# Transformer block with cross-attention and routed experts: expert biases added on VectorE, norms on ScalarE, new instruction orders, the last four chunks as one group of 23 tiles

## The chip, the cores and the metric

The kernel runs on one core of a Trainium2 chip. That core has TensorE (PE in the rows: the matrix array), VectorE (DVE), ScalarE (ACT), GpSimd (POOL), SyncE (SP, which only issues DMAs here), on-chip SBUF and PSUM, and 16 DMA engines to HBM. Each engine runs its own instruction stream in order, and streams meet through semaphores. The metric is device time in microseconds (us) of one execution; lower is better.

## What is computed

Tokens are 128 sequences of 64, with 128 features. In short:

```
x = x + tanh(g_xattn) * xattn(layernorm(x), ctx, ctx, mask)      # 16 heads of 8
x = x + tanh(g_ffn)   * ffn(layernorm(x))
ffn(x): scores = softmax(x @ gate_w.T); the two best of 8 experts per token, weights w_k
        y = sum over k of (w2[e] silu(w1[e] (w_k x) + b1[e]) + b2[e]) * (w3[e] (w_k x) + b3[e])
        z = (silu(x @ sw1.T) * (x @ sw2.T)) @ sw3.T              # shared, 256 wide
        return y + z
```

All four attention biases and the expert biases b1, b2, b3 are non-zero. Arithmetic is float32.

## The kernel before

The 8192 tokens are 16 chunks of 512. Every chunk goes through norm, queries, keys, values, scores, softmax, probabilities times values, output projection, second norm, gate and the shared network. Then GpSimd scatters each token's row, scaled by its two expert weights, into a buffer in HBM that is sorted by expert (`xbin`). Once a **group** of chunks is scattered, its rows are worked off in **tiles** of 256 rows of one expert: `tile_x` (two transposes), `tile_up` (w1 and w3), `tile_down` (w2). The product of the two branches goes to `ybin` in HBM, GpSimd gathers the two rows of each token back (`gather`), and VectorE adds them to the residual (`combine`), which SyncE stores.

A group of n chunks needs 4n + 7 tiles, since every expert's rows are rounded up to whole tiles. The groups are 4, 4, 4, 3 and 1 chunks: 23 + 23 + 23 + 19 + 11 = 99 tiles.

The order of work is written out by hand, as one function `step(s)` for each engine. In step s the chunks s+2 (front: norm, queries, keys, values), s+1 (scores), s (probabilities, output projection), s-1 (second norm, gate, shared network) and s-2 (ranks and scatter) are in work at once, and six tile slots (ten from step 16 on) stand between them. Tiles begin in step 6. So steps 0 to 5 have no tiles, 6 to 13 have a full load, and 17 to 20 have little but tiles.

Biases b2 and b3 are added on TensorE: `bias_rows` (line 1142) is a matmul of 16 rows that opens the accumulation, two of them per tile. ScalarE copies the w3 branch out of PSUM (line 604), and VectorE multiplies it with the w2 branch (line 905). Both norms run on VectorE (lines 750 and 781), after GpSimd's reciprocal root (lines 408 and 410). PSUM bank TB is shared by the transposes and the w2 branch, bank TA by w1 and w3.

The lines by which the prediction names work are, before: 989 transposes of probabilities, 1003 probabilities times values, 1022 output projection, 1062 and 1070 scores, 1081 transposes of the second norm, 1089 gate, 1124 last matmuls of the shared network (z); 1135, 1153, 1156, 1167 the tile's transposes, w1, w3, w2; 448 the scatter and 460 the gather on GpSimd.

Of the kernel before, what the change touches and what calls it, by code (L numbers as in the profile page):

```python
# [17 lines left out]
E = 8  # L18
# [18 lines left out]
GROUPS = [(0, 4), (4, 8), (8, 12), (12, 15), (15, 16)]  # L37
# [9 lines left out]
WROW = 3 * P + 1  # L47
# [3 lines left out]
LAST_STEP = NC + 9  # L51


def slots(s):

    return 6 if s < NC else 10


def first_slot(s):

    return sum(slots(k) for k in range(s)) if s >= 0 else slots(0) * s
# [13 lines left out]
def step_of(q):  # L75

    return next(s for s in range(LAST_STEP) if first_slot(s + 1) > q)

COMBINE_AT = {}
_s = 0
for _g, (_a, _b) in enumerate(GROUPS):
    _s = max(_s, step_of(SLOT_OF[FIRST_TILE[_g] + NT[_g] - 1] + 2) + 1)
    for _c in range(_a, _b):
        while len(COMBINE_AT.get(_s, [])) >= (1 if _s < NC else 2):
            _s += 1
        COMBINE_AT.setdefault(_s, []).append(_c)
STEPS = max(max(COMBINE_AT), step_of(LAST_SLOT + 2)) + 2
PARTS = 13  # L90
RING = 4

# [10 lines left out]
C_EVEN = C_TILE + NTMAX  # L103
C_ODD = C_EVEN + 1
C_WHICH = C_ODD + 1
C_END = C_WHICH + 1

# [26 lines left out]
def build(nc, x, ctxT, mask, g_x, g_f, wqT, wkT, wvT, woT, bq, bk, bv, bo, gateT, wcat, b32,  # L134
          sw1T, sw2T, sw3T, consts, out):
    with ExitStack() as ctx:
# [22 lines left out]
        b32_s, b32_t = sb("b32_s", [2 * E, 2, D]), sb("b32_t", [2 * E, 2, D])  # L159
        b32_h, b32_r = sb("b32_h", [2 * E, 2, D], F32R), sb("b32_r", [2 * E, 2, D], F32R)  # L160
# [17 lines left out]
        rs1, rs2 = sb("rs1", [P, CT]), sb("rs2", [P, CT])  # L178
        xn1, xn2 = sb("xn1", [P, CT, D]), sb("xn2", [P, 2, CT, D])
# [3 lines left out]
        vexp = sb("vexp", [P, 3, CB, G, PR * J * VW])  # L183
        smax = sb("smax", [P, 2, PR * G])
        pr = sb("pr", [P, 2, CB, G, PR * S])
# [22 lines left out]
        which = sb("which", [2 * E, len(GROUPS), NTMAX], F32R)  # L208
# [3 lines left out]
        wt = sb("wt", [P, RING, WROW])  # L212
        xr = sb("xr", [P, RING, TP, D])
        xc = sb("xc", [P, 3, T])
        hb = sb("hb", [P, 2, T])
        x3 = sb("x3", [P, 2, T])
# [6 lines left out]
        s_shared, s_b32 = sem("shared_weights_loaded"), sem("expert_biases_loaded")  # L223
# [4 lines left out]
        a_b32h = sem("act_bias_high")  # L228
# [6 lines left out]
        s_xr, s_wt = ([sem(f"{n}{k}") for k in range(RING)] for n in ("tile_rows_loaded", "tile_weights_loaded"))  # L235
# [4 lines left out]
        s_xs = sem("pool_rows_scaled")  # L240
# [7 lines left out]
        a_sa, a_xc, a_h, a_x3 = (sem(n) for n in ("act_shared", "act_tile_xT", "act_tile_h", "act_tile_x3"))  # L248
# [6 lines left out]
        v_prod, v_comb = sem("dve_tile_prod"), sem("dve_rows_added")  # L255
# [22 lines left out]
        def w1(t):  # L278

            return wt[:, t % RING, 0:P]  # L280

        def w3(t):

            return wt[:, t % RING, P:2 * P]

        def w2(t):

            return wt[:, t % RING, 2 * P:3 * P]

        def b1(t):  # L290

            return wt[:, t % RING, 3 * P:3 * P + 1]
# [16 lines left out]
        combined = [c for s in sorted(COMBINE_AT) for c in COMBINE_AT[s]]  # L309

        @block.sync
        def _(sp):
# [28 lines left out]
            def tile_load(t):  # L341
# [10 lines left out]
                wrow = sp.value_load(table[0:1, g, 1, j:j + 1], min_val=0, max_val=(E - 1) * P)  # L352
                if t >= RING:
                    sp.wait_ge(p_x2, t - RING + 1)
                sp.dma_start(wt[:, t % RING, :], wcat[bass.ds(wrow, P), :]).then_inc(s_wt[t % RING], 16)

            def tile_store(t):
                g = tile_group(t)
                j = t - FIRST_TILE[g]
                sp.wait_ge(v_prod, t + 1)  # L360
# [3 lines left out]
            def slot(q):  # L364
                if q - 2 in TILE_AT:
                    tile_store(TILE_AT[q - 2])
                if q + 2 in TILE_AT:
# [954 lines left out]
```

## Time and profile before

| | |
|---|---|
| median of 3 runs | 1107.55 us (1107.16 to 1110.38) |
| profiled execution, device time | 1106.32 us |
| its span, first to last instruction | 1104.5 us |
| TensorE matmuls busy | 862.9 us (78%) |
| VectorE / ScalarE / GpSimd busy | 465.8 / 445.9 / 347.8 us |
| mean granted TensorE clock | 0.789 of full |

Durations below come from the one profiled execution, 1.8 us of which lie outside its span. TensorE is busy the longest. It has two clocks, 2.4 and 1.2 GHz, shown as a granted clock of 1.00 and 0.50, so a stage is read by how long it lasts, how long the engine stood idle in it, and at which clock it worked. Busy time over the whole span tells little here, since the stages differ: filling, steps without tiles, steps with tiles, tiles alone, and the last gathers.

### The profile page before, as it was taken

To read this page: it belongs to the slowest core of one execution; us is meant where nothing else is said; L and a number is where in the kernel's file an instruction comes from. 1 tells how busy PE (TensorE), PEld (TensorE's weight loads), DVE (VectorE), ACT (ScalarE), POOL (GpSimd) and SP (SyncE) were. 2 spreads that over 40 slices of the span, in tenths; PEclk is the share of its full clock that TensorE was granted. 3 is DMA by queue.
4 is the path that set the end of the run, shared out by engine and by line. 5 is a ranking of instruction groups with operands and counts; after the bars stand their busy time and mean duration, and the time that the engine had idled before them with its cause. 6 is when DMAs were issued, how large, how long until landed. Compare 5 with 4: busy or idle time off the path is not lost.

```text
span 1104.5 us, 19617 instructions
## 1 busy us (share of the span) xinstructions
PE 862.9 (78%) x7018; PEld 630.3 (57%) x7018; DVE 465.8 (42%) x1429; ACT 445.9 (40%) x782; POOL 347.8 (31%) x380
## 2 busy tenths in 40 slices
PE   2578887777797979788989898789787888888900
PEld 1356665565575757557666666566565555556600
DVE  2545566566544444455444454544334240101011
ACT  2155654464463545435445454453433422222200
POOL 2000144233131313131325252424244535203265
PEclk9989888888897888968898989888787965555555
DMA  2115533502131313122323132223232535333322
GB/s 76 47 32 204 191 118 136 210 23 62 51 105 46 106 35 100 52 69 67 91 70 105 57 105 66 78 65 90 70 106 70 155 109 148 102 95 103 110 76 67
DMA packets 99745, 101.32 MB, mean 92 GB/s; under 512 B 11568, under 2 KB 78144, under 8 KB 99648
## 3 DMA queue, kind: packets, MB, share of 16 engines
q1 hardware_dynamic: 81248, 63.93, 19.9%
q0 software_dynamic: 8192, 16.79, 5.1%
q10 hardware_dynamic: 10208, 19.33, 4.7%
q8 instruction: 57, 0.93, 0.4%
q14 instruction: 40, 0.33, 0.1%
HBM read 55.58 MB, written 44.43 MB: 91 GB/s over the span
## 4 chain that ended last, share of the span: by engine, by line
PE 66%; DVE 16%; ACT 7%; issue 6%; POOL 3%; DMA 1%; SPq 0%; ACTq 0%; POOLq 0%; DVEq 0%
PE ps L1167 7%; PE ps L1156 7%; PE ps L1142 7%; PE ps L1153 6%; PE ps L1070 6%; PE ps L1003 6%; PE ps L989 4%; PE ps L1114 3%; PE ps L1135 3%; PE ps L1124 3%; POOL yg L460 3%; DVE xn L781 2%; PE ps L1118 2%; ACT qexp L542 2%; PE ps L1062 2%
## 5 line engine op out<-in xcount | busy, mean ns | idle before, releaser
L448 POOL DMA_INDIRECT xbin<-xs,idx x128 | 125.1, 977 | 217.7 <-DVE idx L828 183.3
L905 DVE TENSOR_TENSOR yr<-ps,x 128x256 f32<-128x256 f32 x99 | 42.0, 424 | 335.4 <-PE ps L1167 333.8
L460 POOL DMA_INDIRECT yg<-ybin,idy x128 | 125.1, 977 | 143.1 <-DVE part L898 106.9
L601 ACT ACTIVATE hb<-ps,wt 128x256 f32<-128x256 f32 x99 | 46.9, 474 | 199.2 <-PE ps L1156 199.1
L408 POOL TENSOR_TENSOR ve<-mv,eps_s 128x4 f32<-128x4 f32 x32 | 6.4, 201 | 346.7 <-DVE mv L736 346.7
L872 DVE TENSOR_REDUCE smax<-ps 128x8 f32<-128x512 f32 x128 | 87.1, 680 | 65.9 <-PE ps L1070 65.9
L989 PE MATMUL ps<-cst,pr 128*128 128x128 f32 x512 | 90.4, 305 | 21.8 <-ACT prT L520 21.8
L520 ACT ACTIVATE prT<-ps 128x512 f32<-128x512 f32 x128 | 76.4, 597 | 74.1 <-PE ps L989 73.1
L1070 PEld LDWEIGHTS ps<-kexp,qexp 64*128 64x128 f32 x1024 | 97.2, 262 | 3.8
L1070 PE MATMUL ps<-kexp,qexp 64*128 64x128 f32 x1024 | 96.2, 348 | 0.0
L989 PEld LDWEIGHTS ps<-cst,pr 128*128 128x128 f32 x512 | 67.4, 158 | 45.8 <-issue 25.4
L1156 PE MATMUL ps<-wt,xc 128*128 128x128 f32 x396 | 91.9, 369 | 0.0
L1142 PE MATMUL ps<-b_r,which 16*128 16x256 f32 x198 | 91.2, 461 | 0.6 <-DVE yr L905 0.6
L1167 PE MATMUL ps<-wt,hb 128*128 128x128 f32 x396 | 91.4, 367 | 0.0
L877 DVE TENSOR_TENSOR pr<-ps,smax 128x512 f32<-128x512 f32 x128 | 88.5, 691 | 4.4
L595 ACT ACTIVATE xc<-ps 128x256 f32<-128x256 f32 x99 | 38.1, 384 | 128.3 <-PE ps L1135 128.2
L1153 PE MATMUL ps<-xc,wt 128*128 128x256 f32 x198 | 85.0, 522 | 0.0
L1142 PEld LDWEIGHTS ps<-b_r,which 16*128 16x128 f32 x198 | 44.1, 223 | 64.9 <-issue 58.3
L1156 PEld LDWEIGHTS ps<-wt,xc 128*128 128x128 f32 x396 | 68.7, 246 | 16.7 <-issue 9.2
L1167 PEld LDWEIGHTS ps<-wt,hb 128*128 128x128 f32 x396 | 68.3, 244 | 16.7 <-issue 9.2
L1135 PE MATMUL ps<-cst,xr 128*128 128x128 f32 x198 | 51.3, 351 | 27.6 <-DVE yr L905 25.0
L1003 PEld LDWEIGHTS ps<-vexp,prT 128*64 128x64 f32 x2048 | 62.3, 138 | 17.5 <-issue 9.5
(126 smaller groups left out, 1304.6 us busy)
## 6 DMA issues: line engine op xcount, KB each, us to landing
wt<-in_wcat SPq DMA_DIRECT2D x99, 192.5 KB, 2.4
xbin<-zero ACTq DMA_DIRECT2D x8, 2304.0 KB, 11.7
xr<-xbin SPq DMA_DIRECT2D x99, 128.0 KB, 2.1
ybin<-yr SPq DMA_DIRECT2D x99, 128.0 KB, 1.8
xin<-in_x SPq DMA_DIRECT2D x16, 256.0 KB, 2.7
cT<-in_ctxT SPq DMA_DIRECT2D x16, 256.0 KB, 2.8
part<-in_x SPq DMA_DIRECT2D x16, 256.0 KB, 2.8
out<-part SPq DMA_DIRECT2D x16, 256.0 KB, 2.9
```

What stands on the lines that cost most here:

```text
L448: pool.indirect_dma_start(out=xbin[GROUP_OF[r] % 2], out_offset=bass.IndirectOffsetOnAxis(ap=idx[:, r, k, i:i + 1], axis=0), in_=xs[:, k, ...
L460: pool.indirect_dma_start(out=yg[:, combined.index(c) % 2, k, i, :], out_offset=None, in_=ybin[GROUP_OF[c]], in_offset=bass.IndirectOffset ...
L872: dve.reduce_max(smax[:, r, :], s4, AX.X).then_inc(v_max, 1)
L877: dve.tensor_tensor(part_of, s4.rearrange("q (b a) k -> q b a k", b=2), bc(smax[:, r, :].rearrange("q (b a) -> q b a", b=2), 3, S), ALU.su ...
L989: last = pe.transpose(ps[:, PTB, g * P:g * P + P], pr[:, n % 2, b, g, :], ident)
L1003: last = pe.matmul(ps[S * j:S * j + S, PVB, col:col + w], prT[:, one, g, S * j:S * j + S], vexp[:, n % 3, BURST * i + one, g, w * j:w * j ...
L1070: last = pe.matmul(o[:, b % 2, :, pair, :], qexp[S * r:S * r + S, m % 2, b, 2 * pair:2 * pair + 2, :].rearrange("f m q -> f (m q)"), kexp[ ...
L1135: last = pe.transpose(ps[:, TB, P * i:P * i + P], xr[:, t % RING, i, :], ident)
L1142: pe.matmul(o.rearrange("p (a d) -> p a d", a=TP), which[:, g, j:j + 1].broadcast_to([2 * E, P]), bc(b32_r[:, k, :], 1, TP), start=True, s ...
L1153: pe.matmul(ps[:, TA, 0:T], w1(t), xc[:, t % 3, :], start=True, stop=True)
L1156: last = pe.matmul(ps[:, TA, T + P * i:T + P * i + P], xc[:, t % 3, P * i:P * i + P], w3(t), start=False, stop=(i == TP - 1))
L1167: last = pe.matmul(ps[:, TB, T + P * i:T + P * i + P], hb[:, t % 2, P * i:P * i + P], w2(t), start=False, stop=(i == TP - 1))
```

## The change

1. **Groups.** 4, 4, 4 and 4 chunks, so 92 tiles. Six slots in every step.
2. **Biases.** `bias_rows` and its tables are gone. The weights of a tile carry b3 and b2 spread over the partitions (641 columns for 385, six buffers for four). One VectorE instruction adds both biases to both branches out of PSUM (`tile_x3_x2`, 128x512), and GpSimd multiplies the branches (`tile_out`, 128x256). ScalarE's copy of the w3 branch is gone. Bank TB holds w3 and w2 now, bank TA the transposes and w1; w3 has moved from `tile_up` to `tile_down`.
3. **Norms.** VectorE only forms minus mean times reciprocal root (128x4), and ScalarE applies scale and offset, four activations of 128x128 for each norm.
4. **tanh(g_ffn)** is applied in `combine` and not to the w3 branch.
5. **Orders.** All `step` functions are laid anew, with chunks s, s-1, s-2 and s-3 in work in step s and tiles one chunk earlier. The gate no longer waits for the row indices of the chunk before (`v_idx`); the front's transposes do. There is one buffer less of probabilities and of values. Of the last six chunks, four gather into the freed probabilities' buffer, so that 32 gathers don't wait for `combine`.

```diff
-GROUPS = [(0, 4), (4, 8), (8, 12), (12, 15), (15, 16)]
+GROUPS = [(0, 4), (4, 8), (8, 12), (12, 16)]
...
-    _q = max(_q, first_slot(_b + 2) + 1)
+    _q = max(_q, SLOTS * (_b + 3) + FIRST_SLOT)
...
+            def tile_out(t):
+                pool.wait_ge(v_x32, t + 1)
+                if t >= 3:
+                    pool.wait_ge(*stored(t - 3))
+                pool.tensor_tensor(yr[:, t % 3, :, :], x32[:, t % 2, 0, :, :], x32[:, t % 2, 1, :, :], ALU.mult).then_inc(s_mul, 1)
...
+            def ln2(d):
+                act.wait_ge(v_nm2, d + 1)
...
+                for i in range(CT):
+                    last = act.activation(xn2[:, d % 2, i, :], part[:, d % PARTS, i, :], ACT.Identity,
+                                          bias=nm2[:, i:i + 1], scale=rs2[:, i:i + 1])
...
-                if t >= 2:
-                    act.wait_ge(v_prod, t - 1)
-                act.activation(x3[:, t % 2, :], ps[:, TA, T:2 * T], ACT.Copy, scale=tgf[:, 0:1]).then_inc(a_x3, 1)
...
+            def tile_x3_x2(t):
                 dve.wait_ge(p_x2, t + 1)
...
+                if t >= 2:
+                    dve.wait_ge(s_mul, t - 1)
+                dve.tensor_tensor(x32[:, t % 2, :, :, :], ps[:, TB, :].rearrange("p (k a d) -> p k a d", k=2, a=TP), b32(t),
+                                  ALU.add).then_inc(v_x32, 1)
...
             def gate(d):
                 pe.wait_ge(a_x2t, d + 1)
-                if d:
-                    pe.wait_ge(v_idx, d)
...
+            def tile_down(t):
+                pe.wait_ge(a_h, t + 1)
+                if t:
+                    pe.wait_ge(v_x32, t)
                 for i in range(TP):
-                    last = pe.matmul(ps[:, TA, T + P * i:T + P * i + P], xc[:, t % 3, P * i:P * i + P], w3(t), start=False,
-                                     stop=(i == TP - 1))
...
+                    pe.matmul(ps[:, TB, P * i:P * i + P], xc[:, t % 4, P * i:P * i + P], w3(t), start=True, stop=True)
```

Three places show what the orders do. First TensorE in a step with tiles, from the output projection to the transposes of the second norm. Before:

```order
L1022 MATMUL ps<-wo_s,oT 64x128 x16
L989 MATMUL ps<-cst,pr 128x128 x4
L1135 MATMUL ps<-cst,xr 128x128 x2
L989 MATMUL ps<-cst,pr 128x128 x4
L1153 MATMUL ps<-xc,wt 128x256
L1142 MATMUL ps<-b_r,which 128x256
L1156 MATMUL ps<-wt,xc 128x128 x2
L1142 MATMUL ps<-b_r,which 128x256
L1167 MATMUL ps<-wt,hb 128x128 x2
L1135 MATMUL ps<-cst,xr 128x128 x2
L989 MATMUL ps<-cst,pr 128x128 x4
L1081 MATMUL ps<-cst,xn 128x128 x4
```

The same place in the changed kernel, where line 1076 is the output projection, 1037 the transposes of probabilities, 1121 and 1129 scores, 1106 values, 1204 a tile's transposes, 1220 and 1222 w3 and w2, 1051 probabilities times values:

```order
L1076 MATMUL ps<-wo_s,oT 64x128 x16
L1204 MATMUL ps<-cst,xr 128x128 x2
L1037 MATMUL ps<-cst,pr 128x128 x4
L1121 MATMUL ps<-mkneg,idupq_bf 128x512 x2
L1129 MATMUL ps<-kexp,qexp 128x2x64 x8
L1037 MATMUL ps<-cst,pr 128x128 x4
L1106 MATMUL ps<-wv_s,cT 64x64 x16
L1220 MATMUL ps<-wt,xc 128x128 x2
L1222 MATMUL ps<-wt,hb 128x128 x2
L1051 MATMUL ps<-vexp,prT 64x18 x32
L1037 MATMUL ps<-cst,pr 128x128 x4
L1121 MATMUL ps<-mkneg,idupq_bf 128x512 x2
```

Two score groups, the values and one probabilities-times-values now follow the projection, where one tile and three transposes did; the second norm's transposes come after them. Second, GpSimd in a step with tiles, before and then in the changed kernel, where line 495 is the gather, 503 `tile_out`, 464 the scaling of the rows and 476 the scatter:

```order
L408 TENSOR_TENSOR ve<-mv,eps_s 128x4
L410 TENSOR_TENSOR rs<-ve,pow_s 128x4
L438 TENSOR_TENSOR xs<-xn,top 128x512 x2
L460 DMA yg<-ybin,idy 128x128 x4
L448 DMA xbin<-xs,idx 18432x128 x8
```

```order
L457 TENSOR_TENSOR part<-part,bo_s 128x512
L495 DMA yg<-ybin,idy 128x128 x4
L503 TENSOR_TENSOR yr<-x 128x256 x2
L495 DMA yg<-ybin,idy 128x128 x2
L464 TENSOR_TENSOR xs<-xn,top 128x512 x2
L503 TENSOR_TENSOR yr<-x 128x256 x2
L476 DMA xbin<-xs,idx 18432x128 x8
L503 TENSOR_TENSOR yr<-x 128x256 x2
L495 DMA yg<-ybin,idy 128x128 x2
```

Six tile products per step stand in pairs between GpSimd's scatters and gathers. Third, TensorE in a step that has tiles alone, before (one tile's period) and in the changed kernel (most of a step, where line 1213 is w1):

```order
L1135 MATMUL ps<-cst,xr 128x128 x2
L1153 MATMUL ps<-xc,wt 128x256
L1142 MATMUL ps<-b_r,which 128x256
L1156 MATMUL ps<-wt,xc 128x128 x2
L1142 MATMUL ps<-b_r,which 128x256
L1167 MATMUL ps<-wt,hb 128x128 x2
```

```order
L1204 MATMUL ps<-cst,xr 128x128 x4
L1220 MATMUL ps<-wt,xc 128x128 x2
L1222 MATMUL ps<-wt,hb 128x128 x2
L1204 MATMUL ps<-cst,xr 128x128 x2
L1213 MATMUL ps<-xc,wt 128x256 x2
L1204 MATMUL ps<-cst,xr 128x128 x2
L1213 MATMUL ps<-xc,wt 128x256
L1220 MATMUL ps<-wt,xc 128x128 x2
L1222 MATMUL ps<-wt,hb 128x128 x2
L1220 MATMUL ps<-wt,xc 128x128 x2
L1222 MATMUL ps<-wt,hb 128x128 x2
L1213 MATMUL ps<-xc,wt 128x256
```

The fixed turn of transpose, up and down has become a pattern of six tiles in which equal pieces of neighbouring tiles stand side by side.

## Rows read from the trace of the kernel before

**Rows 1.** Busy time by stage: window, length, engines' busy time (instructions), granted clock, DMA.

```profile
190.00:228.00 38.00, 30.17 (x353) 23.08 (x354) 23.70 (x74) 20.76 (x32) 14.02 (x17) 0.87 0.46 161
605.20:659.80 54.60, 47.12 (x439) 35.19 (x438) 26.92 (x82) 27.27 (x49) 21.14 (x23) 0.91 0.27 81
893.00:1052.00 159.00, 140.77 (x409) 94.73 (x409) 24.09 (x69) 35.12 (x86) 46.52 (x48) 0.50 0.38 109
```

**Rows 2.** The chain that ended last, at z, once per step: start, duration, work.

```profile
191.35 1.78 PE ps L1124 x16
...
228.88 1.78 PE ps L1124 x16
...
272.49 1.78 PE ps L1124 x16
...
605.19 1.79 PE ps L1124 x16
...
659.74 1.79 PE ps L1124 x16
...
770.95 1.79 PE ps L1124 x16
...
879.96 1.79 PE ps L1124 x16
```

**Rows 3.** The longest wait of TensorE in the step from 605.2 to 659.8.

```profile
PE ps L1081 <- DVE xn L781: 2.7, 1, 2.7
```

**Rows 4.** Timeline of TensorE at full clock: start, duration, line, work, count.

```profile
429.85 0.38 PE L1142 MATMUL ps<-b_r,which 16*128 16x256 f32 x1
430.16 0.71 PE L1167 MATMUL ps<-wt,hb 128*128 128x128 f32 x4
```

**Rows 5.** Timeline of one tile's period in the tile-only stage, at half clock.

```profile
1030.21 0.66 PE L1135 MATMUL ps<-cst,xr 128*128 128x128 f32 x2 [0.61 <-DVE yr L905]
...
1030.66 1.06 PE L1153 MATMUL ps<-xc,wt 128*128 128x256 f32 x2
1030.90 0.38 ACT L595 ACTIVATE xc<-ps 128x256 f32<-128x256 f32 x1 [2.09 <-PE ps L1135]
...
1031.65 0.58 PE L1142 MATMUL ps<-b_r,which 16*128 16x256 f32 x1
...
1032.16 1.22 PE L1156 MATMUL ps<-wt,xc 128*128 128x128 f32 x4
...
1033.42 0.47 ACT L601 ACTIVATE hb<-ps,wt 128x256 f32<-128x256 f32 x1 [2.13 <-PE ps L1156]
...
1033.82 1.22 PE L1167 MATMUL ps<-wt,hb 128*128 128x128 f32 x4
1035.08 0.42 DVE L905 TENSOR_TENSOR yr<-ps,x 128x256 f32<-128x256 f32 x1 [5.01 <-PE ps L1167]
...
1035.65 0.66 PE L1135 MATMUL ps<-cst,xr 128*128 128x128 f32 x2 [0.61 <-DVE yr L905]
```

**Rows 6.** Groups by line: shapes, count, busy us, mean ns, idle before it.

```profile
L448 POOL DMA_INDIRECT xbin<-xs,idx x128 | 125.1, 977 | 217.7 <-DVE idx L828 183.3 <-issue 34.4
...
L769 DVE TENSOR_TENSOR part<-ps,part 128x512 f32<-128x512 f32 x16 | 11.1, 691 | 64.6 <-PE ps L1022 64.6
```

**Rows 7.** VectorE's second norm (duration ns min/median/max) and GpSimd's scaling of rows.

```profile
L781 DVE TENSOR_SCALAR xn<-part,mv,rs x64: 331/339/1085, 93.6 to 838.2; 128x128 f32<-128x128 f32 x64
...
619.87 2.05 POOL L438 TENSOR_TENSOR xs<-xn,top 128x512 f32<-128x512 f32 x2 [2.69 <-DVE top L802]
```

**Rows 8.** The last tile's product on VectorE, and the first of the last 32 gathers.

```profile
1052.44 0.42 DVE L905 TENSOR_TENSOR yr<-ps,x 128x256 f32<-128x256 f32 x1 [1.88 <-PE ps L1167]
...
1054.96 1.37 POOL L460 DMA_INDIRECT yg<-ybin,idy  x1 [24.43 <-DVE part L898]
```

**Rows 9.** The start: first softmax maximum, first and last output projection.

```profile
36.32 0.67 DVE L872 TENSOR_REDUCE smax<-ps 128x8 f32<-128x512 f32 x1
...
L1022 PE MATMUL ps<-wo_s,oT x512: 272/273/459, 88.2 to 831.2; 128*64 128x128 f32 x171
```

More of the change, by code:

```diff
@@ L46 @@
 GROUP_OF = [g for g, (a, b) in enumerate(GROUPS) for _ in range(a, b)]
[L47 to L61, printed above, removed]
+WROW = 5 * P + 1
+SLOTS = 6
 TILE_AT = {}
@@ L387, in _ @@
-            load_x(0)
-            load_ctx(0)
-            load_mask(0)
-            load_x(1)
+            step(-1)
             for dst, src in back_loads:
                 sp.dma_start(dst, src).then_inc(s_back, 16)
-            for s in range(-2, STEPS):
+            for s in range(STEPS):
                 step(s)
@@ L495, in _ @@
             pool.wait_ge(s_pset, 8)
-            rstd1(1)
-            for s in range(-1, STEPS):
+            for s in range(STEPS):
                 step(s)
@@ new lines, in step @@
+            def step(s):
+                c0, c1, c2, c3, q = s, s - 1, s - 2, s - 3, SLOTS * s
+                if live(c3):
+                    top_two(c3)
+                if live(c0):
+                    stats1(c0)
+                if q - 7 in TILE_AT:
+                    tile_x3_x2(TILE_AT[q - 7])
+                if live(c3):
+                    route(c3)
+                    shared(c3, 0)
+                if live(c0):
+                    offset1(c0)
+                if q - 6 in TILE_AT:
+                    tile_x3_x2(TILE_AT[q - 6])
+                if live(c3):
+                    rows(c3)
+                    if c3 + 1 == GROUPS[GROUP_OF[c3]][1]:
+                        tile_table(GROUP_OF[c3])
+                        result_rows(GROUP_OF[c3])
+                if live(c1):
+                    scores(c1, 2, 0)
+                if live(c2):
+                    norm(c2, 1)
+                if live(c3):
+                    shared(c3, 1)
+                if live(c1):
+                    scores(c1, 2, 1)
+                if q - 5 in TILE_AT:
+                    tile_x3_x2(TILE_AT[q - 5])
+                for c in COMBINE_AT.get(s - 2, []):
+                    combine(c)
+                if live(c1):
+                    scores(c1, 3, 0)
+                if live(c3):
+                    z_add(c3)
+                if q - 4 in TILE_AT:
+                    tile_x3_x2(TILE_AT[q - 4])
+                if live(c1):
+                    scores(c1, 3, 1)
+                if live(c2):
+                    residual(c2)
+                if live(c0):
+                    scores(c0, 0, 0)
+                    scores(c0, 0, 1)
+                if live(c2):
+                    offset2(c2)
+                if q - 3 in TILE_AT:
+                    tile_x3_x2(TILE_AT[q - 3])
+                if live(c1):
+                    norm(c1, 0)
+                if live(c0):
+                    scores(c0, 1, 0)
+                    scores(c0, 1, 1)
+                if live(c2):
+                    gate_max(c2)
+                if q - 2 in TILE_AT:
+                    tile_x3_x2(TILE_AT[q - 2])
@@ L1264, in _ @@
+            pe.wait_ge(s_ready, 1)
+            for s in range(STEPS):
                 step(s)
```

834 lines of the change are left out of this document (419 added, 415 removed).

## The prediction, made before the changed kernel was run

> **What bounds the kernel now.** I read the views by stage, since the stages have different limits. The first is the table of busy time by stage [rows 1]. In a step with tiles TensorE is busy 47.12 of 54.60 us, and no other engine over 27.3. In a step without tiles it is 30.17 of 38.00; in the tile-only stage 140.77 of 159.00. So TensorE is the bound everywhere but at the ends. But it loses time in two ways that are not work: it stands idle, and it runs at a granted clock of 0.91, 0.87 and 0.50, that is with a part of the time at 1.2 GHz instead of 2.4. The chain of waits gives the length of the steps [rows 2]: 37.5 us without tiles (191.35 to 228.88), 54.5 with tiles (605.19 to 659.74). Its idle time in a tile step is 54.60 - 47.12 = 7.5 us, and the longest single wait, 2.7 us, is for the second norm on VectorE [rows 3]. The last stage is neither: from the first of the last 32 gathers at 1054.96 [rows 8] to the end of the span at 1104.5 it is GpSimd that counts, 49.5 us.
>
> **The change, part by part.** I build the new time stage by stage against the profiled execution, whose span is 1104.5.
>
> *Filling.* Before, step 0 ends with the first output projection, at 88.2 + 1.9 = 90.1 [rows 9]; three fronts have then been worked. The new step 2 ends in the same state, plus the first gate and shared matmul, about 3 us. The new first norm stands behind all of the setup and passes through ScalarE, which the trace of before doesn't show; I add 5 us, an estimate between 0 and 10. VectorE's first maximum at 36.3 had waited for the bias tables, though its scores were ready some 6 us before: subtract 6. That gives 92; from 84 to 98.
>
> *Steps without tiles.* Steps 3, 4, 5 and 6 of the new order. Of 37.5 us, 38.00 - 30.17 = 7.8 are idle. A clock of 0.87 is a quarter of the time at half clock, 9.9 us, which cost half of that, 4.9. So 12.7 us could be had and the rest is work. How much the new order gets isn't in the trace. The case for it is the second norm: before, 0.44 us pieces and one tile covered the way from the projection over VectorE, GpSimd and VectorE to the transposes; now two score groups, the values and one probabilities-times-values do, and three engines' orders are shifted to match. The gate's wait for the indices is gone. Against it, each norm gains a hop, to ScalarE. I take four tenths of 12.7, hence 32.4 us a step. From 28 (the loop from projection through norm, gate, ranks and back to the next projection, added up from its pieces, is about that) to 37.5. The step with the table of a group took 272.49 - 228.88 = 43.6, so 6.1 more, on VectorE, which stays. Sum 4 x 32.4 + 6.1 = 135.7.
>
> *Steps with tiles.* Nine of them (7 to 15) instead of eight. The bias matmuls go: 12 per step, at 0.31 us from start to start at full clock [rows 4], 3.7 us, all on TensorE's path. ScalarE's copy (0.47 us, six per step) and VectorE's eight norm instructions go, ScalarE's eight norm activations and a longer VectorE instruction per tile come (0.69 for 0.42 us, by the equal-shaped one in [rows 6]). Both engines stay near 27 of 46 us, hidden under TensorE. To be had besides: 7.5 idle and, at a clock of 0.91, 4.9 from half clock; four tenths again, 4.9. So 54.5 - 3.7 - 4.9 = 45.9 us; from 38.5 (all had) to 50.8 (nothing had). Two of the nine have a group's table, half of 6.1 each with tiles as cover. Sum 9 x 45.9 + 6 = 419.
>
> *Running out.* Before, the two steps from 770.95 to 879.96 took 109.0 with 16 tiles. The new steps 16 and 17 hold like work with 12; four tiles less at 5.4 us, and the rest in the ratio 45.9/54.5, gives (109.0 - 21.8) x 0.84 = 73.4. Step 18 has only the last chunk's ranks and five tiles, but the first tile of the last group waits there for the chain gate - two best - ranks - eight scatters (1.28 us each from start to start, 10.3) - row load, some 20 us: I take 25. Sum 98.
>
> *Tiles alone.* Before, 5.44 us per tile (1030.21 to 1035.65), at half clock: transposes 0.45, w1 1.00, bias 0.51, w3 1.15, bias 0.51, w2 1.22, and 0.61 idle for VectorE's product [rows 5]. Without the biases the work is 3.75. But the new order sets equal pieces side by side, and then each waits for the reader of the one before: a second transpose for ScalarE's 0.38 us copy, a second w1 for the 0.47 us activation (about 0.7 idle each time), a second w3/w2 for VectorE's 0.69 us addition (0.9). Laying out six tiles by these durations, in the order above, I get nine such gaps, 6.4 us, and 28.9 us per step, 4.8 per tile. Three such steps and one of 21.8 (no tiles behind it): 108.5 for 22 tiles, where before some 30 took 159. That is where the seven tiles less are saved.
>
> *The end.* Still 32 gathers after the last tile, paced by GpSimd. The last tile's way to them grows by the longer addition (0.3) and GpSimd's product. 2.05 us for two of 128x512 [rows 7] gives 0.5 for 128x256; with its second tensor input I take 0.65, and with waits on both hops 1.2 in all. From the last product's start, 1052.44, to the first gather are 2.5 us [rows 8], and the store is as before: 49.5 + 2.5 + 1.2 = 53.2. That the gathers no longer wait for the addition buys nothing, as they hadn't waited after the first.
>
> *Sum.* 92 + 135.7 + 419 + 98 + 108.5 + 53.2 = 906. With 1.8 us outside the span 908, and the median lies 1.2 above the profiled execution: 909.
>
> *Contention.* The second norm took 0.34 us per instruction in the median and up to 1.085 [rows 7]. The long ones ran while GpSimd scaled rows, so the two engines do get in each other's way, and GpSimd gets 92 products more. VectorE was busy 26.92 of 54.60 us [rows 1], so I put this at nothing. "SBUF — State Buffer", section "Who interferes with whom", of the Trainium skill says that a VectorE instruction with two SBUF inputs contends with a GpSimd one that reads SBUF, while one with a single SBUF input doesn't. By that rule the additions out of PSUM are free and only the 32 instructions of `combine` meet the products; 32 x 0.65 = 21 us on VectorE, and 930 for the sum if none of it were hidden.
>
> **Rivals.**
>
> *A. The new order hides nothing.* Only biases and tiles are saved. For it: the chunk's own chains are unchanged, each norm has one hop more, and the order was laid for durations that a half clock stretches. Steps of 50.8 and 37.5: 909 + 9 x 4.9 + 4 x 5.1 + 3 = 976.
>
> *B. The tile-only stage at full clock.* For it: less idle before the stage begins. Against it: before, the clock was 0.50 through 159 us with TensorE busy 89%, and the new order has more gaps. TensorE's pieces, 22.5 us of a step, would halve, and the gaps for the others' 0.38 to 0.69 us stay and grow a little: 18.4 us per step, 39 us less, 870.
>
> *C. The order hides nearly all.* TensorE then sees no gap, and its clock stays up: 38.5 and 28 us: 909 - 9 x 7.4 - 4 x 4.4 = 825.
>
> *D. Slower: tile products behind GpSimd's scatters.* GpSimd works in order, and the product of a tile now stands in its queue. Before, it stood waiting for the row indices 183.3 us in 15 waits, 12.2 each [rows 6], with nothing behind it that mattered; then come eight scatters, 10.3. Now the tile's product stands behind both, the addition waits for it after two tiles, bank TB stays full, and TensorE's next w3 waits. If this were all on the path, the twelve steps from 7 to 18 would each take 22.5 us more: 909 + 270 = 1179. It decides from 198/12 = 16.5 us per step. Against it: in the new order two scores and a norm follow the indices, not precede them, and the pairs of products before the scatter clear both buffers. Between the w2 of the third and of the fourth tile of a step TensorE has some 10 us of other pieces, about as long as the scatters. "GPSIMD Engine Reference", section "Engine selection", of the Trainium skill speaks against the move too: it wants elementwise work on VectorE, since GpSimd takes about twice as long with two inputs. The trace agrees in size: 1.03 us for 128x512 on GpSimd [rows 7] with 0.69 on VectorE [rows 6].
>
> *E.* That the change doesn't do what it says is possible only for the clock and the hiding, which are A; tiles and biases are counted in the order.
>
> **How the numbers follow.** Forecast (885 to 945) 55%, A 20%, B 12%, C 8%, D 4%, the rest elsewhere. The likeliest time is 909. The range 860 to 985 takes in A and B and leaves out C and D. A measurement of this kernel can tell about 0.3% from no change. All cases but D lie far below: faster 95%, same 1%, slower 4%.
>
> **What would show it.** Right: z to z in about 46 us in tile steps, with a granted clock over 0.9 and no TensorE wait on VectorE's norm; 32 to 33 us without tiles; in the tile-only stage 28.9 us per six tiles at a clock of 0.50; the first of the last gathers some 50 us before the end. If waits of the addition for GpSimd's product are among the longest, D is at work. If the clock in the steps is as before and idle time too, A. The forecast is wrong if the tile-only stage has another period, since all of it is laid out from one row per piece, or if the steps gain well over half of what idle time and clock take, for which four tenths is my choice and not a measurement.

## The result and the profile after

The changed kernel takes 778.49 us (median of 4 runs, 777.55 to 782.4), the kernel before 1107.36 beside it. The ratio is 0.704, with an interval of 0.7005 to 0.7069. The prediction was 909 us with a range from 860 to 985, so it had the direction right and missed the size by 131 us. The profiled execution took 779.25, with a span of 777.4; the span before was 1104.5.

The page of the changed kernel, its totals and the clock in 40 slices of the span:

```profile
PE 618.9 (80%) x6736; PEld 496.4 (64%) x6736; DVE 458.2 (59%) x1295; ACT 442.9 (57%) x794; POOL 414.9 (53%) x472
...
PEclk9998999999999999999999999999997966776555
```

VectorE and ScalarE are as busy as before in total. TensorE's matmuls went from 862.9 to 618.9 us, and its mean clock from 0.789 to 0.906: some matmuls are gone, and the others ran faster. GpSimd went from 347.8 to 414.9 us, most of it the 92 products. By stage (window, length, busy time, clock, DMA), to be held against [rows 1]:

```profile
99.00:127.70 28.70, 26.65 (x354) 20.37 (x353) 21.68 (x67) 23.11 (x39) 13.81 (x16) 1.00 0.38 133
259.40:294.80 35.40, 35.40 (x427) 29.61 (x426) 26.14 (x73) 27.58 (x50) 17.83 (x21) 1.00 0.48 143
404.50:439.90 35.40, 35.40 (x427) 29.60 (x426) 27.16 (x75) 27.57 (x50) 25.88 (x29) 1.00 0.55 158
624.20:723.40 99.20, 62.17 (x274) 48.17 (x272) 23.91 (x33) 19.31 (x45) 52.34 (x59) 0.69 0.57 160
```

The lines are a step without tiles, two steps with tiles, and the tile-only stage. In a step with tiles TensorE is now busy for all of its 35.40 us, at full clock; before it was busy 47.12 of 54.60 at 0.91. The chain that ended last, at the projection that ends a front and at z (start, duration, work), answers to [rows 2]:

```profile
73.57 1.90 PE ps L1076 x32
...
99.00 1.98 PE ps L1192 x16
...
127.69 1.98 PE ps L1192 x16
...
194.15 1.90 PE ps L1076 x32
...
404.54 1.78 PE ps L1192 x16
...
439.90 1.78 PE ps L1192 x16
...
517.04 1.90 PE ps L1076 x32
```

Stage by stage, with the forecast's own bounds between the stages:

| stage | predicted | measured | difference |
|---|---|---|---|
| filling, to the end of step 2 | 92 | 75.5 | -16.5 |
| four steps without tiles | 135.7 | 120.6 | -15.1 |
| nine steps with tiles | 419 | 322.9 | -96.1 |
| running out | 98 | 105.2 | +7.2 |
| tiles alone | 108.5 | 99.2 | -9.3 |
| end | 53.2 | 54.0 | +0.8 |

A step without tiles now takes 28.7 us (99.00 to 127.69). Three quarters of the miss is in the steps with tiles. TensorE's waits from 190 to 517 us (line, waited for: us in total, times, longest) show what is left of idle time there:

```profile
PE ps L1063 <- DVE sh L942: 4.3, 2, 2.3
```

The 2.7 us wait for the second norm [rows 3] is gone. What is left over 1 us are two waits for VectorE, in the two steps in which it also makes a group's table; those take 39.8 and 39.5 us. After 600 us the tiles alone do wait:

```profile
PE ps L1204 <- DMA xr<-xbin: 18.5, 6, 4.9
PE ps L1220 <- DVE x L962: 10.4, 7, 2.7
```

There the row loads are late, and a long wait costs twice. This is TensorE's timeline around one of them (start, duration, work, idle before), with the window from 672 to 679 us:

```profile
665.31 0.61 PE L1222 MATMUL ps<-wt,hb 128*128 128x128 f32 x4
670.53 0.69 PE L1204 MATMUL ps<-cst,xr 128*128 128x128 f32 x2 [4.61 <-DMA xr<-xbin]
671.01 1.06 PE L1220 MATMUL ps<-wt,xc 128*128 128x128 f32 x4
...
679.29 0.61 PE L1222 MATMUL ps<-wt,hb 128*128 128x128 f32 x4
```

```profile
672.00:679.00 7.00, 5.83 (x23) 4.58 (x22) 1.38 (x2) 1.35 (x4) 5.76 (x7) 0.50 0.70 202
```

Ahead of the wait four pieces of 128x128 take 0.61 us, at 2.4 GHz. After 4.61 us of idleness the same shape takes 1.06 us, and the granted clock is 0.50, which is 1.2 GHz; some 8 us later it takes 0.61 again.

GpSimd's product of a tile, which rival D was about (duration ns min/median/max, and who waited for it):

```profile
L503 POOL TENSOR_TENSOR yr<-x x92: 720/729/1166, 213.6 to 724.4; 128x256 f32<-128x256 f32 x92
...
  DVE x L962: 7.1, 1
```

One wait of 7.1 us in the whole run is not the 22.5 per step of that rival. The last product is one of five that took longer, next to VectorE's additions of `combine` (line 953), which read two tiles in SBUF:

```profile
724.24 1.87 DVE L953 SCALAR_TENSOR_TENSOR part<-pr,tgf,part 128x512 f32<-128x512 f32 x2
724.40 1.16 POOL L503 TENSOR_TENSOR yr<-x 128x256 f32<-128x256 f32 x1 [2.19 <-DVE x L962]
```

The end took about what was forecast: the first of the last gathers, with its wait for the last store, starts at 727.72, 49.7 us before the end of the span [rows 8].

```profile
727.72 0.98 POOL L495 DMA_INDIRECT pr<-ybin,idy  x1 [2.16 <-DMA ybin<-yr]
```

### The profile page after: what moved, and what is told of

The parts are those of the page before. It is cut to its first block, busy times and chain, and to the rows that moved or that the text cites. A ratio compares the mean times of both kernels' runs of the same rounds, so it can differ in the third digit from the quotient of the medians.

```text
span 777.4 us, 19046 instructions
## 1 busy us (share of the span) xinstructions
PE 618.9 (80%) x6736; PEld 496.4 (64%) x6736; DVE 458.2 (59%) x1295; ACT 442.9 (57%) x794; POOL 414.9 (53%) x472
## 4 chain that ended last, share of the span: by engine, by line
PE 59%; issue 12%; POOL 12%; DVE 8%; ACT 4%; DMA 2%; SPq 1%; POOLq 0%; ACTq 0%; DVEq 0%
PE ps L1129 7%; PE ps L1051 7%; PE ps L1037 6%; POOL yg L495 4%; PE ps L1076 4%; PE ps L1220 4%; POOL pr L495 4%; PE ps L1213 4%; PE ps L1192 4%; PE ps L1174 3%; PE ps L1222 3%; PE ps L1182 3%; PE ps L1121 3%; POOL yr L503 2%; PE ps L1106 2%
## 5 line engine op out<-in xcount | busy, mean ns | idle before, releaser
L503 POOL TENSOR_TENSOR yr<-x 128x256 f32<-128x256 f32 x92 | 69.2, 754 | 106.5 <-DVE x L962 105.7
L962 DVE TENSOR_TENSOR x<-ps,wt 128x512 f32<-128x512 f32 x92 | 63.2, 687 | 94.9 <-PE ps L1222 82.5
L495 POOL DMA_INDIRECT yg<-ybin,idy x96 | 92.7, 965 | 25.2 <-issue 22.9
L1220 PE MATMUL ps<-wt,xc 128*128 128x128 f32 x368 | 67.2, 312 | 11.7 <-DVE x L962 10.8
L1129 PEld LDWEIGHTS ps<-kexp,qexp 64*128 64x128 f32 x1024 | 74.3, 205 | 2.0
L1213 PE MATMUL ps<-xc,wt 128*128 128x256 f32 x184 | 65.7, 442 | 11.8 <-ACT hb L680 6.1
L1129 PE MATMUL ps<-kexp,qexp 64*128 64x128 f32 x1024 | 73.9, 288 | 0.0
L570 ACT ACTIVATE pr<-pr 128x1024 f32<-128x1024 f32 x64 | 67.4, 1053 | 0.2
L1051 PE MATMUL ps<-vexp,prT 128*64 128x18 f32 x2048 | 65.2, 211 | 0.2 <-ACT prT L576 0.2
L1222 PE MATMUL ps<-wt,hb 128*128 128x128 f32 x368 | 63.9, 302 | 0.0
```

The source lines that it names most:

```text
L495: pool.indirect_dma_start(out=gathered(c)[:, j // 2, i, :], out_offset=None, in_=ybin[GROUP_OF[c]], in_offset=bass.IndirectOffsetOnAxis(ap ...
L503: pool.tensor_tensor(yr[:, t % 3, :, :], x32[:, t % 2, 0, :, :], x32[:, t % 2, 1, :, :], ALU.mult).then_inc(s_mul, 1)
L1051: last = pe.matmul(ps[S * j:S * j + S, PVB, col:col + w], prT[:, one, g, S * j:S * j + S], vexp[:, n % 2, BURST * i + one, g, w * j:w * j ...
L1129: last = pe.matmul(o[:, b % 2, :, pair, :], qexp[S * r:S * r + S, m % 2, b, 2 * pair:2 * pair + 2, :].rearrange("f m q -> f (m q)"), kexp[ ...
L1213: pe.matmul(ps[:, TA, T:2 * T], w1(t), xc[:, t % 4, :], start=True, stop=True).then_inc(p_g, 1)
L1220: pe.matmul(ps[:, TB, P * i:P * i + P], xc[:, t % 4, P * i:P * i + P], w3(t), start=True, stop=True)
```

## The experiments

Each ratio is to the kernel before, run on the same chip. The two main theories: that the gain is the **order** (no idle time, so a high clock), or that it is the **bias matmuls**, which cost more than their own 0.31 us.

**b_nobias.** The kernel before without its bias matmuls; b2 and b3 are left out.

```diff
-                bias_rows(ps[:, TA, T:2 * T], t, 0)
...
-                bias_rows(ps[:, TB, T:2 * T], t, 1)
```

> The kernel before without its bias matmuls (b2 and b3 are left out of the computation); nothing else is changed. Theory 1 (the bias matmuls cost their own time, at either clock): a tile-only period of 5.44 - 1.0 = 4.4 us at the same clock of 0.50, steps with tiles of about 51 us, in all some 1030 us. Theory 2 (these 16-row matmuls also hold the clock down and slow their neighbours): the clock in the tile-only stage rises over 0.6, the period falls under 4 us, in all under 1000 us.

Measured: 950.6 us, ratio 0.857 (0.8556 to 0.8585): 158 us less. The 99 tiles of the old groups with two matmuls of 0.31 us each [rows 4] come to 61 us at full clock, so the bias matmuls cost 2.6 times that. The tile-only stage of this run:

```profile
805.00:909.00 104.00, 58.17 (x354) 50.11 (x353) 27.11 (x74) 35.89 (x88) 48.99 (x51) 0.91 0.62 177
```

Before, TensorE was busy 89% of this stage and its clock was 0.50 [rows 1]. Here it is busy 56%, and the clock is 0.91. More work had the lower clock; so it wasn't idle time that held it down there. Not all of the gain lies in this stage: the last z starts at 795.2 us instead of 879.8, so 85 us were gained in the steps.

**b_all.** The parts without the orders: the orders of before, with biases and product on VectorE, norms on ScalarE, and four groups.

```diff
-                bias_rows(ps[:, TA, T:2 * T], t, 0)
-                bias_rows(ps[:, TB, T:2 * T], t, 1)
+                dve.tensor_tensor(x32[:, t % 2, :, :, :], ps[:, TB, :].rearrange("p (k a d) -> p k a d", k=2, a=TP), b32b(t),
+                                  ALU.add).then_inc(v_x32, 1)
...
+            def ln2(d):
+                act.wait_ge(v_nm2, d + 1)
```

> The kernel before with all the parts of the change but its orders: biases added on VectorE, with the product on VectorE too, norms on ScalarE, four groups of four; every step in the old order with tiles one chunk later. Theory 1 (the new orders bring the larger share): 930 to 1000 us, idle time of TensorE per tile step still 5 us or more and the clock near 0.9. Theory 2 (the parts bring it): under 870 us, with a clock near 1.00 in tile steps.

Measured: 1034.79 us, 0.929 (0.9226 to 0.9355). The parts alone bring 74 of the 329 us, less than either side had asked. It is 84 us slower than b_nobias, which has the same matmuls and seven tiles more. TensorE's waits from 300 to 600:

```profile
PE ps L1087 <- ACT xn L584: 19.1, 6, 4.4
```

In the old order TensorE pays for the norm's hop to ScalarE: the longest wait for it is 4.4 us, for 2.7 before [rows 3].

**a_bias.** The changed kernel with two matmuls of 16 rows per tile put back, ahead of w3 and of w2. They are extra work, and what they write is written over.

```diff
+                extra(ps[:, TB, 0:T])
                 for i in range(TP):
                     pe.matmul(ps[:, TB, P * i:P * i + P], xc[:, t % 4, P * i:P * i + P], w3(t), start=True, stop=True)
+                extra(ps[:, TB, T:2 * T])
```

> The changed kernel with two 16-row matmuls per tile put back ahead of w3 and w2; their result is written over, so they are pure extra work. Theory 1 (own time only, TensorE is full in a tile step): 12 x 0.31 = 3.7 us per tile step, 39.1 for 35.4, clock 1.00, in all about 820 us. Theory 2 (they slow their neighbours too): the w3 and w2 rows go from 0.44 back to 0.64 and 0.55 us from start to start, tile steps of 41 us or more, in all 835 to 860 us, and if they hold the clock down, over 870.

Measured: 878.86 us, 0.7926 (0.7909 to 0.7943), 100 us above the changed kernel. The chain and the windows:

```profile
394.34 1.78 PE ps L1195 x16
...
435.35 1.78 PE ps L1195 x16
```

```profile
394.30:476.30 82.00, 82.00 (x874) 64.08 (x873) 55.58 (x148) 55.53 (x100) 51.43 (x58) 1.00 0.47 135
715.00:825.00 110.00, 90.56 (x255) 58.20 (x254) 21.56 (x29) 14.68 (x34) 41.53 (x47) 0.50 0.38 109
```

A step grows from 35.4 to 41.0 us at full clock with no idle time: 5.6 us for 12 matmuls, 0.47 each. The timeline shows how:

```profile
416.21 0.38 PE L1223 MATMUL ps<-bm_m,bm_w 16*128 16x256 f32 x1
416.52 0.71 PE L1227 MATMUL ps<-wt,xc 128*128 128x128 f32 x4
417.16 0.38 PE L1223 MATMUL ps<-bm_m,bm_w 16*128 16x256 f32 x1
417.47 0.71 PE L1230 MATMUL ps<-wt,hb 128*128 128x128 f32 x4
418.02 0.60 PE L1040 MATMUL ps<-cst,pr 128*128 128x128 f32 x4
```

From start to start the extra matmul takes 0.31 us, and the four pieces behind it 0.64 and 0.55; in the changed kernel the same pieces take 0.44 and 0.45:

```profile
424.51 0.61 PE L1220 MATMUL ps<-wt,xc 128*128 128x128 f32 x4
424.95 0.61 PE L1222 MATMUL ps<-wt,hb 128*128 128x128 f32 x4
425.40 0.60 PE L1037 MATMUL ps<-cst,pr 128*128 128x128 f32 x4
```

In these steps the clock stayed at 1.00 in spite of the 16 rows. In the tile-only stage it is back at 0.50, with TensorE busy 82%. Both halves of the loss are there.

**a_proddve.** The changed kernel with the tile's product on VectorE.

```diff
-                pool.tensor_tensor(yr[:, t % 3, :, :], x32[:, t % 2, 0, :, :], x32[:, t % 2, 1, :, :], ALU.mult).then_inc(s_mul, 1)
+                dve.tensor_tensor(yr[:, t % 3, :, :], x32[:, t % 2, 0, :, :], x32[:, t % 2, 1, :, :], ALU.mult).then_inc(s_mul, 1)
```

> The changed kernel with the tile's product on VectorE, right behind the addition, and not on GpSimd. Theory 1 (in tile steps both engines have room, so the place of the product doesn't matter there): tile steps stay at 35.4 to 36 us. In the tile-only stage stores no longer wait in line behind gathers on GpSimd, so the waits of the transposes for their rows (18.5 us there) shrink: 765 to 780 us in all. Rival (VectorE's queue gets late and TensorE waits for the addition): tile steps over 37 us, over 795 us.

Measured: 770.57 us, 0.6948 (0.6937 to 0.696): 8 us faster. The time lies in the range of the first theory, but its reason failed: the row waits stay, 18.2 us (18.5 in the changed kernel), so the product on GpSimd wasn't what made the rows late. Where the 8 us come from isn't shown. "GPSIMD Engine Reference", section "Engine selection", of the Trainium skill, which wants such work on VectorE, is right here in sign, and the size is 1% of the whole. One product takes 0.73 us on GpSimd and 0.42 on VectorE, 1.7 times as long, where the page has about twice.

**a_bias128.** a_bias with the same two matmuls over 128 rows instead of 16.

```diff
-            bm_w, bm_m = sb("bm_w", [2 * E, 1], F32R), sb("bm_m", [2 * E, D], F32R)
+            bm_w, bm_m = sb("bm_w", [P, 1], F32R), sb("bm_m", [P, D], F32R)
```

> As the kernel with the two extra matmuls per tile, but with operands of 128 rows instead of 16; their result is written over too. That kernel took 878.9 us, with 41.0 us per tile step and a clock of 0.50 in the tile-only stage. Theory 1 (any extra matmul of 256 columns costs this): the same, 870 to 890 us, clock 0.50 at the end. Theory 2 (the few rows are what keeps the clock down and delays the next weights): the tile-only stage at a clock over 0.65 as in the changed kernel, in all 810 to 850 us.

Measured: 792.19 us, 0.7157 (0.7132 to 0.7182). With eight times the rows it is 87 us faster than a_bias, and 14 above the changed kernel, less than either theory had asked. A step with tiles takes 36.8 us: 1.4 more than in the changed kernel, 0.12 for each of the 12 matmuls, where 16 rows cost 0.47.

```profile
421.04 0.38 PE L1223 MATMUL ps<-bm_m,bm_w 128*128 128x256 f32 x1
421.26 0.61 PE L1227 MATMUL ps<-wt,xc 128*128 128x128 f32 x4
421.62 0.36 PE L1223 MATMUL ps<-bm_m,bm_w 128*128 128x256 f32 x1
421.82 0.61 PE L1230 MATMUL ps<-wt,hb 128*128 128x128 f32 x4
```

From start to start w3's pieces take 0.36 us instead of 0.64. Those of w2 take 0.54 (the next work starts at 422.36) for 0.55, so not every neighbour gains. The weight loads of w3's four pieces (PEld), in a_bias and then here:

```profile
416.52 0.52 PEld L1227 LDWEIGHTS ps<-wt,xc 128*128 128x128 f32 x4
```

```profile
421.15 0.53 PEld L1227 LDWEIGHTS ps<-wt,xc 128*128 128x128 f32 x4
```

Behind the matmul of 16 rows the next load starts 0.31 us after that matmul's start, together with the first piece itself. Behind the one of 128 rows it starts after 0.11 us, under the matmul, and the first piece follows after 0.22. It is so in each of the 62 extra matmuls that a_bias's trace has between 300 and 520 us: the next load starts 0.31 us after them, for a median of 0.08 in this run. This is the delay that few rows bring. The tile-only stage has a clock of 0.81 for 0.50:

```profile
630.00:730.00 100.00, 61.64 (x322) 48.95 (x322) 23.43 (x33) 19.70 (x46) 56.45 (x63) 0.81 0.58 164
```

"TensorE: Matmul & The Clock Gate", section "LDWEIGHTS (loading the stationary operand)", of the Trainium skill says that loading 32 rows takes as long as loading 128. The trace agrees for the load itself: 0.18 us (median of 184) with 16 rows, 0.19 with 128. What the rows change is when the next load starts, and that sets the time.

**a_groups5.** The changed kernel with the old five groups.

```diff
-GROUPS = [(0, 4), (4, 8), (8, 12), (12, 16)]
+GROUPS = [(0, 4), (4, 8), (8, 12), (12, 15), (15, 16)]
```

> The changed kernel with the five groups of before (4, 4, 4, 3, 1 chunks; 99 tiles). Theory 1 (seven tiles more in the tile-only stage, at 4.5 us each): 31 us more, 805 to 815 us. Rival (the three-chunk group starts a step earlier and 24 of the last 32 gathers go under the tiles of the last group, which shortens the end by up to 30 us): 775 to 790 us.

Measured: 781.1 us, 0.7063 (0.7036 to 0.7091). The interval overlaps that of the changed kernel, so grouping the last four chunks together brings nothing in all. The tiles do cost time, and it comes back elsewhere. The last w2 of a_groups5 and of the changed kernel:

```profile
748.31 1.06 PE L1222 MATMUL ps<-wt,hb 128*128 128x128 f32 x4
```

```profile
722.53 1.06 PE L1222 MATMUL ps<-wt,hb 128*128 128x128 f32 x4
```

With 99 tiles TensorE ends 25.8 us later. But from this line to the end of the span, at 776.3 and 777.4, it is 28.0 us instead of 54.9, since 12 gathers are left by then instead of 32. That is the rival written down before the run.

**a_normdve.** The changed kernel with both norms back on VectorE.

```diff
-                dve.scalar_tensor_tensor(nm1[:, :], mv1[:, :, 0], -1.0, rs1[:, :], ALU.mult, ALU.mult).then_inc(v_nm1, 1)
+                for i in range(CT):
+                    last = dve.tensor_scalar(xn1[:, i, :], xin[:, f % 2, i, :], mv1[:, i, 0:1], rs1[:, i:i + 1],
+                                             ALU.subtract, ALU.mult)
```

> The changed kernel with both norms back on VectorE, at the place where it forms the offsets. Theory 1 (in the new order the engine of the norm doesn't matter, since TensorE is full for 35.4 us and both others have room): tile steps 35.4 to 36.5 us, 775 to 790 us. Rival (the norm on VectorE meets GpSimd's scaling and products, up to 1.1 us per instruction as before, and the way from projection to the second norm's transposes grows past its cover): tile steps over 38 us, over 800 us.

Measured: 782.78 us, 0.7069 (0.7022 to 0.7116), again not to be told from the changed kernel. In the new order neither engine is late.

**b_bias.** The kernel before with only biases and product on VectorE: b_all with the old groups, and the norms where they were. Against b_all it is this and the like for the first norm:

```diff
-GROUPS = [(0, 4), (4, 8), (8, 12), (12, 16)]
+GROUPS = [(0, 4), (4, 8), (8, 12), (12, 15), (15, 16)]
...
-            def ln2(d):
-                act.wait_ge(v_nm2, d + 1)
```

> The kernel before with the biases added on VectorE, with the product there too and the banks of the changed kernel; norms, groups and orders as before. The kernel without bias matmuls took 950.6 us, that with all parts in the old order 1034.8. Theory 1 (norms on ScalarE in the old order are what lost those 84 us): 950 to 985 us. Theory 2 (the new bank use is: in the old turn of transposes, up and down each waits for a reader, in the tile-only stage above all): 1020 to 1070 us.

Measured: 1010.15 us, 0.912 (0.9088 to 0.9152), between the ranges of the two theories. The norms' move and the groups cost some 25 us in the old order. But the 60 us to b_nobias lie elsewhere. About half of them are in the tile-only stage: from the last z to the last w2 it is 134 us here and 108 in b_nobias. TensorE's waits there, of b_bias from 850 to 960 and of b_nobias from 805 to 909:

```profile
PE ps L1121 <- DMA xr<-xbin: 26.5, 20, 2.6
PE ps L1129 <- issue: 13.0, 25, 0.5
```

```profile
PE ps L1135 <- DMA xr<-xbin: 32.2, 23, 3.1
```

Late rows aren't the difference, as b_nobias waits for them even longer. It has neither the 13.0 us ahead of w1 (line 1129), 0.5 for each tile, nor so low a clock: 0.91 in its window, 0.82 in this one. That fits the second theory, that each wait in the new banks is for a reader, but no run changes the banks alone.

**b_bias128.** The kernel before with its bias matmuls over 128 rows: the table of biases repeated eight times, the mask that picks one expert's made for all 128. The same is computed.

```diff
-                pe.matmul(o.rearrange("p (a d) -> p a d", a=TP), which[:, g, j:j + 1].broadcast_to([2 * E, P]),
+                pe.matmul(o.rearrange("p (a d) -> p a d", a=TP), which[:, g, j:j + 1].broadcast_to([P, P]),
...
-        "b32": np.repeat(np.stack([np.asarray(L0_ffn_b3), np.asarray(L0_ffn_b2)], 1), 2, 0),
+        "b32": np.tile(np.repeat(np.stack([np.asarray(L0_ffn_b3), np.asarray(L0_ffn_b2)], 1), 2, 0), (E, 1, 1)),
```

> The kernel before with its bias matmuls made 128 rows instead of 16 (the rows beyond the 16 select nothing, so the result is the same); nothing else is changed. Theory 1 (the few rows are the cost, not the instructions): 960 to 1000 us, against 1107 before and 950.6 with no bias matmuls at all, and a clock over 0.8 in the tile-only stage. Theory 2 (the costs of 16 rows seen in the changed kernel belong to its new order): 1080 us or more.

Measured: 970.51 us, 0.8751 (0.8708 to 0.8793). The number of rows alone is worth 137 us, with the order, the parts and the count of matmuls as before. The tile-only stage goes from a clock of 0.50 to 0.91:

```profile
820.00:925.00 105.00, 61.55 (x395) 54.01 (x395) 24.02 (x59) 33.89 (x83) 50.54 (x52) 0.91 0.61 171
```

**b_groups.** The kernel before with four groups.

```diff
-GROUPS = [(0, 4), (4, 8), (8, 12), (12, 15), (15, 16)]
+GROUPS = [(0, 4), (4, 8), (8, 12), (12, 16)]
```

> The kernel before with the last four chunks as one group of 23 tiles, nothing else. Theory 1 (seven tiles less at 5.44 us in a stage that TensorE bounds): 38 us less, about 1070 us. Rival (the four chunks of the last group can start only one step later, and TensorE runs dry before them): 1085 to 1105 us.

Measured: 1103.77 us (10 runs), 0.9976 (0.9951 to 1.0001). Seven tiles fewer at 5.4 us should be 38 us by my count; 4 came, at the edge of what can be told from none. TensorE's longest wait from 880 to 1052 says where the rest is:

```profile
PE ps L1135 <- DMA xr<-xbin: 33.3, 3, 28.6
```

The kernel before has no such wait there. Four chunks are a group only once the last of them is scattered, so TensorE stands idle for 28.6 us ahead of the last group. The rival of this run was right too.

**b_fill.** b_nobias with four matmuls of no use ahead of the wait for the second norm.

```diff
             def x2_t(d):
-                pe.wait_ge(s_xn2, d + 1)
                 pe.wait_ge(a_v, min(NC, d + 3))
+                for i in range(4):
+                    pe.matmul(ps[:, M0, :].rearrange('p (a n) -> p a n', a=2), ident, filler, start=True, stop=True)
+                pe.wait_ge(s_xn2, d + 1)
```

> The kernel before without bias matmuls (b2 and b3 left out, 950.6 us), with four extra matmuls of 128x512 in the gap ahead of the second norm's transposes; their result is written over. Theory 1 (idle time makes the clock fall, and the fallen clock costs more than the gap): the clock in tile steps rises from 0.85 to over 0.9 and the whole gets no longer, 935 to 955 us. Theory 2 (the clock in the steps doesn't hang on this gap): clock unchanged, and up to 15 times 0.5 to 1.5 us more, 955 to 975.

Measured: 929.62 us, 0.8402 (0.8377 to 0.8427): 21 us faster than b_nobias, with more work, and below the range of either theory. Windows over the same five steps with tiles, first b_nobias, then b_fill:

```profile
410.00:660.00 250.00, 204.05 (x2113) 165.69 (x2111) 139.50 (x438) 134.17 (x239) 90.52 (x97) 0.88 0.30 86
```

```profile
405.00:640.70 235.70, 203.34 (x2150) 159.17 (x2149) 138.98 (x437) 133.61 (x237) 90.39 (x97) 0.96 0.31 91
```

The busy time is the same although there are more matmuls in it, since the clock rises from 0.88 to 0.96, and the steps are 14 us shorter in all. TensorE's idle time in them falls from 46 to 32 us, and with it goes the time at the lower clock: here the idle time did hold it down.

**a_rows6.** a_proddve with six buffers for tile rows instead of four, and each load issued two tiles earlier.

```diff
-                if t >= RING:
-                    sp.wait_ge(p_tx, t - RING + 1)
+                if t >= RRING:
+                    sp.wait_ge(p_tx, t - RRING + 1)
...
+                if k + 2 in TILE_AT and TILE_AT[k + 2] not in first:
+                    rows_load(TILE_AT[k + 2])
```

> The changed kernel with the product on VectorE (770.6 us) and six buffers for tile rows instead of four, whose loads are issued two tiles earlier. Theory 1 (in the tile-only stage TensorE waits 18 us for row loads that stand behind stores in SyncE's queue): 750 to 762 us. Rival (the loads are late because HBM and the DMA engines are loaded, or other waits fill the gap): 765 to 775 us.

Measured: 755.88 us, 0.682 (0.6799 to 0.6841), the best of all: 23 us below the changed kernel. TensorE's waits from 600 to 703:

```profile
PE ps L1222 <- DVE x L960: 11.9, 10, 2.5
PE ps L1206 <- DMA xr<-xbin: 6.2, 6, 2.6
```

The waits for rows fall from 18.2 to 6.2 us, 12 us, and the run gains 15 over a_proddve. The clock from 625 to 700 is 0.89; in the like stage of a_proddve it was 0.76. The buffers and the earlier issue weren't tried apart.

**The sums.** From the biases' side: 1107 to 879 (a_bias: all but the bias matmuls' removal), then 778. From the orders' side: 1108 to 1035 (b_all), then 771 (a_proddve, where the product stands on the same engine), 264 us for the orders with what came along: two more buffers for weights, gathers into the freed buffer, and the gate's wait that is gone. The two don't add up as separate gains: without bias matmuls the old order stands at 951, with them the new one at 879.

## Why the prediction was wrong

**The step that failed is the one for the steps with tiles**, "four tenths again, 4.9. So 54.5 - 3.7 - 4.9 = 45.9 us". It was 35.4, below the bound of 38.5 that I had called all had. Two terms of it were off.

- Share of idle time and half clock that is regained: I took four tenths of 12.4 us, a choice without a row. It was all of it: TensorE is busy 35.40 of 35.40 at a clock of 1.00. This term is 7.5 of the 10.5 us per step. The mechanism was that of rival C, to which I had given 8%. Without idle time the clock didn't fall either, and b_fill shows the same from the other side: with 14 us less idle time the clock rose from 0.88 to 0.96. So the two parts of the loss go together, and a share of them was the wrong form for the estimate.
- The bias matmuls: 12 x 0.31 = 3.7 us. a_bias shows 5.6, since the weight loads behind each are late too. I had read the start-to-start time of the matmul itself [rows 4] and not that of its neighbour. This term is 1.9 us; 1.1 of the 10.5 remain without an experiment.

**Steps without tiles**: 28.7 for 32.4 in the plain ones. Of 12.7 us that could be had, 8.8 came, seven tenths. The same choice, a smaller error.

**Filling**: 75.5 for 92, also outside its own range (84 to 98). About half of the error is at the very start. I had added 5 us for the norm's hop and taken off 6 for the bias tables, one us in all; the first softmax maximum is at 27.8 us instead of 36.3 [rows 9], 8.5 earlier:

```profile
L928 DVE TENSOR_REDUCE smax<-ps x128: 657/682/693, 27.8 to 552.0; 128x8 f32<-128x512 f32 x128
```

No experiment was aimed at the rest.

**Running out** was 7 us longer than forecast. Steps 16 and 17 took 66.8 us for 73.4. The miss is in the chain that I put at "some 20 us": from the last projection (583.74 + 1.98) to the first tile of the last group it is 35.9 us, and the eight scatters are 10.4 of them (605.61 to 616.04), as priced.

```profile
621.59 0.69 PE L1204 MATMUL ps<-cst,xr 128*128 128x128 f32 x2 [3.43 <-DMA xr<-xbin]
```

**Tiles alone**: 99.2 for 108.5. The sum came close by luck. I had the clock at 0.50 and no wait for rows; it is 0.69, with 18.5 us of row waits. The argument against rival B, that the clock had been 0.50 with TensorE busy 89% and more gaps could only be worse, was wrong: the low clock went with the 16-row matmuls, as b_nobias, b_bias128 and a_bias128 show from three sides. The trace of before could not show this, since there was no stage of tiles without them. The sum itself has a small slip: the four pieces as I list them come to 3.82 us per tile, not 3.75.

**The groups**: "That is where the seven tiles less are saved" was half of the account. The tiles are saved there (25.8 us in a_groups5), but the same grouping leaves more gathers for the end in the new order and made TensorE wait 28.6 us in the old one. Neither b_groups nor a_groups5 shows a gain to speak of.

**The end** came within 1 us, 54.0 for 53.2, though its product took 1.16 us for the 0.65 priced. **Rival D** was rightly kept small: all that the product's place on GpSimd costs is the 8 us of a_proddve.

**Contention** is real and was rightly put at nearly nothing. Five of the 92 products took 1.16 us instead of 0.73, and six of the 32 additions of `combine` 1.10 instead of 0.75, all of these next to each other: some 4 us of engine time, not the 21 of the forecast's worst case. The additions out of PSUM, with one input in SBUF, never took over 0.69. In both the trace agrees with the rule in "SBUF — State Buffer", section "Who interferes with whom", of the Trainium skill. But that page exempts a VectorE instruction with one SBUF input only outside the two-port modes, which I had left out: the second norm has one SBUF input as well and was stretched to 1.085 us [rows 7]. And the 1.03 us against 0.69 that I said agree in size with a factor of about two are a factor of 1.5.

**Rival A** fell: in the steps with tiles the idle time is gone.

What stays open: why few rows hold the clock down (shown only for 16 against 128 rows, in the tile-only stage); which engine's order did it, as they weren't tried apart; where a_proddve has its 8 us from; and the half of the 60 us between b_bias and b_nobias that lies in the steps.

## What to carry to other kernels

Price a small matmul by what it does to the starts of the matmuls behind it too, not by its own row alone, and if it can't be moved to another engine, try it with all 128 rows: that alone was worth 137 us in the kernel before. Where a bound engine is idle for part of each step and its clock is below full, treat both as one loss. The new order regained it whole in the steps with tiles, and seven tenths of it in those without. So compute the step as work at full clock and look for a reason why it should not come to that. Once it does, the late loads are next: buffers and an earlier issue were worth 15 us here. And ask of a saving what waits for it: larger groups saved seven tiles and lost the same time, in waiting for the group or in gathers left for the end.

## What the runs showed that I had not expected

- A matmul of 16 rows, 256 columns, next to ones of 128 rows takes 0.31 us from start to start, and the weight load behind it starts only then. A step with twelve of them grows by 5.6 us, and with twelve of 128 rows by 1.4. Kernel before, rows changed alone: 1107.7 to 970.5 us.
- With such matmuls in each tile the clock stood at 0.50 through whole stages where TensorE was busy 82% and 89%; without them, or with 128 rows, it was 0.69 to 0.91 at 56% to 63%. In full steps with tiles it stayed at 1.00 even with them.
- Four matmuls without use, in one gap per step, made the kernel without bias matmuls 21 us faster.
